# Setup of the second stage's weights moved from GpSimd and VectorE to ScalarE, and a new order of every engine's loop

### What does this kernel compute?

```python
# L0, 16 heads of 16
q = relu(x @ Wq + bq); k = relu(c @ Wk + bk); v = relu(c @ Wv + bv)
scores = where(query_mask, q @ k.T / sqrt(16), 1e-9)
x = layernorm(softmax(scores) @ v + x) * gamma + beta
# L1 part 1, Mamba2 block, 8 heads of 64, state 128
zxbcdt = rms(x, norm_w) @ in_proj_w              # 256 -> 1288
z, xBC, dt = split(zxbcdt)                       # 512, 768, 8
dt = softplus(dt + dt_bias)
xBC = silu(conv_b + causal_conv4(xBC, conv_w))
xh, Bm, Cm = split(xBC)                          # 512, 128, 128
h_t = h_{t-1} * exp(dt * A) + dt * xh * Bm;  y_t = h_t . Cm    # scan over 128 tokens
y = y + D_skip * xh
x = x + rms(y * silu(z), gnorm_w) @ out_proj_w
# L1 part 2, 8 heads of 32
q = ln(x) @ Wq1; k = c @ Wk1; v = c @ Wv1
out = x + softmax(q @ k.T / sqrt(32) + padding) @ v @ Wo
```

### Which lines change?

The scaling and rounding of the in-projection's weights goes to ScalarE, which writes the rounded parts `wnh` and `wdt` directly from the raw weights with a scale per partition (`scaled`, at its step 5). VectorE makes the rests in one operation each (`win_low`), with the scale applied again in the operation. The eight identities become one broadcast copy on ScalarE; the scaling of `wout` and `wq1` is done there as well, at step 6 (`scaled_later`). GpSimd has none of it left. The order of the pieces is new on every engine, with new lags (the first pieces on PE come at step 4 in place of 1), two more steps, and a new list of banks. The pieces themselves are the same. PE's order, the setup and the parts of other lists that matter:

```diff
-STEPS = NG + 9
+STEPS = NG + 11
...
-                if s == 4:
+                if s == 6:
...
-                dec_in(s - 7, 1)
-                dec_in(s - 7, 0)
-                load_m(s - 4)
-                load_c(s - 4)
-                store(s - 9)
-                load_u(s - 6)
-                load_t(s - 5)
-                load_x(s - 3)
-                dec_out(s - 6)
+                load_t(s - 7)
+                dec_in(s - 9, 1)
+                load_x(s - 5)
+                load_c(s - 5)
+                dec_out(s - 8)
+                store(s - 11)
+                load_m(s - 5)
+                load_u(s - 7)
+                dec_in(s - 8, 0)
...
-                tn(s - 2, 0)
-                nt(s - 3, 0)
-                ht(s - 5, 1)
-                y(s - 4, 0)
-                sT(s - 2, 0)
-                q1(s - 5, 0)
-                q1(s - 5, 1)
-                bx(s - 4, 1)
-                gm(s - 4, 1)
-                dp(s - 3, 0)
-                tn(s - 2, 1)
-                sC(s - 5, 0)
-                av(s - 2, 0)
-                av(s - 2, 1)
-                av(s - 2, 2)
-                cp(s - 3, 0)
-                y(s - 4, 1)
-                cp(s - 3, 1)
-                av(s - 2, 3)
-                k1(s - 3, 0)
-                k1(s - 3, 1)
-                o(s - 4, 0)
-                tC(s - 5, 0)
-                q(s - 1, 0)
-                ot(s - 2, 0)
-                cp(s - 3, 2)
-                sT(s - 2, 1)
-                cp(s - 3, 3)
-                bd(s - 3, 0)
-                cp(s - 3, 4)
-                q(s - 1, 1)
-                z(s - 3, 0)
-                av(s - 2, 4)
-                av(s - 2, 5)
-                av(s - 2, 6)
-                tC(s - 5, 1)
-                av(s - 2, 7)
-                cp(s - 3, 5)
-                tC(s - 5, 2)
-                k(s - 1, 0)
-                ot(s - 2, 1)
-                k(s - 1, 1)
-                o(s - 4, 1)
-                sA(s - 1, 0)
-                tC(s - 5, 3)
-                z(s - 3, 1)
-                oC(s - 5, 0)
-                oC(s - 5, 1)
-                v(s - 1, 0)
-                bx(s - 3, 0)
-                sA(s - 1, 1)
-                v1(s - 3, 0)
-                ht(s - 4, 0)
-                gm(s - 3, 0)
-                wp(s - 5, 0)
+                sT(s - 6, 0)
+                y(s - 8, 1)
+                tC(s - 9, 3)
+                cp(s - 7, 0)
+                dp(s - 7, 0)
+                q(s - 5, 1)
+                cp(s - 7, 1)
+                av(s - 6, 0)
+                av(s - 6, 1)
+                oC(s - 9, 0)
+                av(s - 6, 2)
+                oC(s - 9, 1)
+                av(s - 6, 3)
+                tn(s - 6, 1)
+                o(s - 8, 1)
+                ot(s - 6, 0)
+                cp(s - 7, 2)
+                ht(s - 8, 0)
+                cp(s - 7, 3)
+                sT(s - 6, 1)
+                bd(s - 7, 0)
+                cp(s - 7, 4)
+                z(s - 7, 0)
+                av(s - 6, 4)
+                av(s - 6, 5)
+                av(s - 6, 6)
+                av(s - 6, 7)
+                ht(s - 8, 1)
+                cp(s - 7, 5)
+                q1(s - 8, 0)
+                q1(s - 8, 1)
+                ot(s - 6, 1)
+                k1(s - 6, 0)
+                sC(s - 8, 0)
+                wp(s - 9, 0)
+                v(s - 5, 0)
+                bx(s - 7, 0)
+                k1(s - 6, 1)
+                gm(s - 7, 0)
+                tC(s - 8, 0)
+                z(s - 7, 1)
+                sA(s - 5, 0)
+                y(s - 7, 0)
+                tC(s - 8, 1)
+                k(s - 4, 0)
+                k(s - 4, 1)
+                q(s - 4, 0)
+                sA(s - 5, 1)
+                bx(s - 7, 1)
+                tC(s - 8, 2)
+                tn(s - 5, 0)
+                v1(s - 6, 0)
+                gm(s - 7, 1)
+                nt(s - 6, 0)
+                o(s - 7, 0)
...
-                        e.wait_ge(z_id8, 8)
+                        e.wait_ge(z_id8, 1)
...
                 e.tensor_scalar(kb[:, i, :], pc[:, 2:4], par[:, i:i + 1], None, ALU.mult).then_inc(z_sq, 1)
+            e.tensor_scalar(pz[:, :], pc[:, 4:6], 0.5, None, ALU.mult).then_inc(z_pz, 1)
             e.wait_ge(d_wv, 16)
             e.tensor_copy(wvh[:, :, :], wv_f).then_inc(z_hi, 1)
             e.wait_ge(d_row, 32)
             parts(bvr[:, :], 256, vbias[:, :], 0.25)
+            e.tensor_scalar(keep[:, :], mrow[:, :], 0.0, None, ALU.is_equal).then_inc(z_sq, 1)
             e.wait_ge(z_v, 1)
+            e.wait_ge(z_sq, 4)
             e.tensor_scalar(onesr[:, :], ident[:, :], 0.0, 1.0, ALU.mult, ALU.add).then_inc(z_oh, 1)
 
-            def late():
+            def win_low():
                 e.wait_ge(z_lo, 3)
-                e.wait_ge(z_wz, 4)
+                e.wait_ge(z_pz, 1)
                 for k in range(2):
-                    step(e.tensor_copy(wnh[:, k, :], stage[k][:, 0:1280]))
-                    for i in range(2):
-                        step(e.tensor_copy(wdt[:, k, i, 0:8], stage[k][:, 1280:1288]))
-                    e.tensor_tensor(wdt[:, k, 0, 8:16], stage[k][:, 1280:1288], wdt[:, k, 0, 0:8].bitcast(F32), ALU.subtract)
-                    step(e.tensor_scalar(wdt[:, k, 1, 8:16], stage[k][:, 1280:1288], 0.0, None, ALU.mult))
-                    e.tensor_tensor(wnl[:, k, :], stage[k][:, 0:1280], wnh[:, k, :].bitcast(F32), ALU.subtract).then_inc(z_split, 1)
-                e.tensor_scalar(keep[:, :], mrow[:, :], 0.0, None, ALU.is_equal).then_inc(z_sq, 1)
+                    e.wait_ge(z_wh, k + 1)
+                    for lo, hi, c in ((0, 512, pz[:, k:k + 1]), (512, 1280, pc[:, 4 + k:5 + k])):
+                        e.scalar_tensor_tensor(out=wnl[:, k, lo:hi], in0=stage[k][:, lo:hi], scalar=c,
+                                               in1=wnh[:, k, lo:hi].bitcast(F32), op0=ALU.mult, op1=ALU.subtract)
+                    e.scalar_tensor_tensor(out=wdt[:, k, 0, 8:16], in0=stage[k][:, 1280:1288], scalar=pc[:, 4 + k:5 + k],
+                                           in1=wdt[:, k, 0, 0:8].bitcast(F32), op0=ALU.mult, op1=ALU.subtract)
+                    e.tensor_scalar(wdt[:, k, 1, 8:16], stage[k][:, 1280:1288], 0.0, None, ALU.mult).then_inc(z_split, 1)
+
+            def masks():
                 step(e.tensor_scalar(negm[:, :], mrow[:, :], 0.0, -1.0e9, ALU.not_equal, ALU.mult))
                 parts(negm[:, :], 128, maskb[:, :], 1.0)
                 e.wait_ge(z_ea, 1)
                 step(e.tensor_scalar(negA[:, :], negA[:, :], -1.0, None, ALU.mult))
-                e.wait_ge(z_split, 2)
-                e.wait_ge(z_sq, 4)
 
             for s in range(STEPS):
-                if s == 2:
-                    late()
+                if s == 5:
+                    win_low()
+                if s == 5:
+                    masks()
...
+                mA(s - 4, 0)
+                mA(s - 4, 1)
+                mA(s - 4, 2)
+                yd(s - 6, 0)
+                xs(s - 5, 1)
+                mA(s - 4, 3)
+                x2(s - 5, 1)
+                nm(s - 4, 0)
+                mA(s - 4, 4)
+                mA(s - 4, 5)
+                mA(s - 4, 6)
+                mA(s - 4, 7)
...
+
+            def scaled():
+                e.wait_ge(d_small, 16 * 4)
+                e.activation(cw[:, :, :], cw[:, :, :], ACT.Copy, scale=0.5).then_inc(z_cw, 1)
+                e.wait_ge(d_win, 32)
+                e.wait_ge(z_pz, 1)
+                for k in range(2):
+                    for lo, hi, c in ((0, 512, pz[:, k:k + 1]), (512, 1280, pc[:, 4 + k:5 + k])):
+                        e.activation(wnh[:, k, lo:hi], stage[k][:, lo:hi], ACT.Copy, scale=c)
+                    for i in range(2):
+                        op = e.activation(wdt[:, k, i, 0:8], stage[k][:, 1280:1288], ACT.Copy, scale=pc[:, 4 + k:5 + k])
+                    op.then_inc(z_wh, 1)
+
+                e.activation(id8[:, :, :], ident[:, :].unsqueeze(1).to_broadcast([128, 8, 128]), ACT.Copy).then_inc(z_id8, 1)
+
+            def scaled_later():
+                e.wait_ge(d_wout, 16)
+                for k in range(4):
+                    e.activation(wout[:, k, :], wout[:, k, :], ACT.Copy, scale=pc[:, 6 + k:7 + k]).then_inc(z_wo2, 1)
+                e.wait_ge(d_wq1, 16)
+                for k in range(2):
+                    e.activation(wq1[:, k, :], wq1u[:, k, :], ACT.Copy, scale=pc[:, 10 + k:11 + k]).then_inc(z_wq1, 1)
+
             for s in range(STEPS):
+                if s == 5:
+                    scaled()
+                if s == 6:
+                    scaled_later()
+                de(s - 7, 2)
+                ac(s - 7, 1)
+                qe(s - 5, 1)
+                dq(s - 7, 0)
+                th(s - 7, 0)
+                oT(s - 9, 0)
+                oa(s - 6, 0)
+                th(s - 7, 1)
+                v1e(s - 7, 0)
...
-            def late():
-                e.wait_ge(d_small, 16 * 4)
```

(316 more changed lines are left out.)

### Where does the old version spend its time?

How to read it: one execution, slowest core, us unless ns; L and a number is a source line. 1 busy time by engine, 2 the same in 40 slices (tenths; PEclk the granted TensorE clock), 3 DMA queues, 4 the chain that set the end, 5 groups by cost and what they waited for, 6 DMA issues and landing times. The chain is left out here.

```text
span 1473.7 us, 42007 instructions
## 1 busy us (share of the span) xinstructions
PE 1379.9 (94%) x15112; PEld 1175.2 (80%) x15112; DVE 1238.6 (84%) x3050; ACT 1097.1 (74%) x3300; POOL 922.4 (63%) x1125
## 2 busy tenths in 40 slices
PE   3789999999999999999999999999999999999986
PEld 2677888888888888888888888888888888888774
DVE  6389898888898888889888888888888988888892
ACT  2466888777788777778877778877777887777764
POOL 4445757666666666676766666666667676665663
PEclk8699999999999999999999999999999999999997
DMA  5021121122111112212202111211221220211110
GB/s 183 16 62 62 41 70 70 31 69 70 50 62 69 52 48 70 69 42 70 70 30 69 70 51 60 70 49 51 70 70 41 70 70 31 69 62 52 43 40 15
DMA packets 41132, 86.91 MB, mean 59 GB/s; under 512 B 5728, under 2 KB 10976, under 8 KB 40928
## 3 DMA queue, kind: packets, MB, share of 16 engines
q1 hardware_dynamic: 39632, 81.96, 17.1%
q10 hardware_dynamic: 1296, 2.27, 0.4%
HBM read 75.53 MB, written 8.68 MB: 57 GB/s over the span
## 5 line engine op out<-in xcount | busy, mean ns | idle before, releaser
L848 DVE SCALAR_TENSOR_TENSOR ACC<-bank,cw,ACC 128x250 f32<-128x250 f32 (+2 forms) x576 | 271.2, 472 | 25.2 <-ACT ACC L1278 19.2
L1518 POOL TENSOR_TENSOR Y<-Y,SZ 128x512 f32<-128x512 f32 x64 | 140.6, 2197 | 202.2 <-DVE Y L900 202.2
L294 PE MATMUL bank<-xnT,wnl 128*128 128x256 f32 x640 | 202.1, 316 | 1.5 <-ACT PC L1351 0.7
L1188 ACT ACTIVATE PTA<-bank 128x512 f32<-128x512 f32 x256 | 136.3, 603 | 80.1 <-PE bank L391 80.1
L1351 ACT ACTIVATE PC<-bank,stc 128x128 f32<-128x128 f32 x512 | 183.0, 415 | 7.3 <-DVE stc L957 4.8
L294 PE MATMUL bank<-xnL,wnh 128*128 128x256 f32 x640 | 179.5, 280 | 0.0
L294 PE MATMUL bank<-xnT,wnh 128*128 128x256 f32 x640 | 179.3, 280 | 0.0
L707 DVE TENSOR_REDUCE sta<-bank 128x4 f32<-128x512 f32 x256 | 165.7, 679 | 4.2 <-PE bank L354 4.2
L872 DVE TENSOR_TENSOR_SCAN L<-DB,id 128x1024 f32<-128x1024 f32 x64 | 146.1, 2283 | 0.0
L294 PEld LDWEIGHTS bank<-xnT,wnl 128*128 128x128 f32 x640 | 121.0, 189 | 29.4 <-issue 26.2
L1548 POOL TENSOR_TENSOR PC<-PC,stc 128x512 f32<-128x512 f32 x128 | 133.3, 1042 | 10.3 <-DVE stc L964 10.3
(11 more groups left out here) (182 smaller groups left out, 4264.5 us busy)
## 6 DMA issues: line engine op xcount, KB each, us to landing
DB<-dec_scratch SPq DMA_DIRECT2D x64, 512.0 KB, 4.8
xT<-in_xT SPq DMA_DIRECT2D x32, 256.0 KB, 4.2
cT<-in_cT SPq DMA_DIRECT2D x32, 256.0 KB, 5.1
xt<-in_xt SPq DMA_DIRECT2D x32, 256.0 KB, 3.2
cU<-in_cT SPq DMA_DIRECT2D x32, 256.0 KB, 2.7
out_x<-X SPq DMA_DIRECT2D x32, 256.0 KB, 2.0
QM<-qm_rows SPq DMA_DIRECT2D x32, 128.0 KB, 4.9
XC<-in_win ACTq DMA_DIRECT2D x2, 644.0 KB, 9.1
```

What stands on the lines that cost most here:

```text
L294: mm = e.matmul(t[:, c0:c0 + T], wt[:, k, m:m + 128], x[:, k, :], start=(n == 0), stop=(n == 5))
L848: e.scalar_tensor_tensor(out=w, in0=t[:, 0:T].rearrange("p (b t) -> p b t", b=NB)[:, :, 0:125 + k], scalar=cw[:, c, k:k + 1], in1=w, op0=A ...
L1188: e.activation(PTA[n % 4][:, :, :], t[:, :].rearrange("p (i k) -> p i k", i=4), ACT.Exp).then_inc(s_eA, 1)
L1518: e.tensor_tensor(cv(Y[b][:, :]), cv(Y[b][:, :]), SZ[:, :, b * 128:(b + 1) * 128], ALU.mult).then_inc(s_ga, 1)
```

### How fast was the old version?

| what | value |
|---|---|
| device time, median | 1472.45 us |
| profiled execution, its own time | 1475.54 us |
| its span | 1473.7 us, 42007 instructions |
| PE matmuls busy | 1379.9 us, 94% |
| VectorE (DVE) busy | 1238.6 us, 84% |
| ScalarE (ACT) busy | 1097.1 us, 74% |
| GpSimd (POOL) busy | 922.4 us, 63% |
| in-projection and others, three fp32r parts (L294), each 640 matmuls from xnT, xnL | 202.1, 179.5, 179.3 us |
| convolution taps on DVE (L848) x576 | 271.2 us |

### What was expected?

TensorE (PE) was taken to bound the kernel, busy 291.09 of 300 us in the middle. From 1472.5 us, minus 33 (1.1 per group over 30 groups), minus 5 at the start, plus 3 for drain: 1437 us, range 1413 to 1466.

### Faster or slower?

The edit saved 2.3% of the run time.

The changed kernel takes 1439.95 us (1438.09 to 1440.89), the one before in the same rounds 1473.07 us: a ratio of 0.9774, interval 0.9757 to 0.9791, 33 us or 2.3% faster. The prediction was 1437 us, with a range of 1413 to 1466.

A forecast was written before the change was run, and what follows sets the result against it.

The forecast's parts named there:

- The price of an excursion: PE, each group: 0.2 us per excursion (entering 0.11, leaving taken as equal); ten become seven, 0.6 us per group less.
- PE's 0.90 us wait for xh: Transposes of xh on PE, waiting for ScalarE each step: moved behind probabilities-with-values matmuls, 0.9 us of wait goes.
- 0.4 us of new waits: PE, each group: 0.4 us of new waits come, as VectorE and ScalarE are busy and reordered too.
- 1.1 us per group: Middle of the kernel: net saving from fewer excursions and changed waits, 33 us over 30 groups.
- 5 us saved at the start: Start: first reductions go ahead of VectorE's shortened second-stage weight work, which first scores awaited 9.96 us; 5 us net saved.
- 3 us lost at the end: End of the kernel: a longer drain, with two more mostly empty pipeline steps, costs 3 us.
- the prediction's estimate of 5 us for this work: Start, ScalarE: about 5 us of new work ahead of the second query projection's eviction, part of it hidden behind transfers.
- The other side: New VectorE and ScalarE orders: PE waits 1.8 us per group, not 1.3; fill and drain 12 us longer; 1481 us; slower 0.10.

### Why the total came out, and which steps of it did not

**Main cause.** Most of the gain is a shorter step of the loop, 43.50 to 42.23 us per group, of the 37.4 us by which the two spans differ, 33.0 lie between groups 4 and 30. Of the 1.27 us, 1.22 are PE's own time: the same matmuls in an order with fewer changes between full-width ones and those of 32 rows, 32 columns or 64 columns. A step had ten excursions from full width (runs of narrow matmuls between full-width ones) and five runs of 32 columns; the changed one has seven and two. The test is the changed kernel with two more excursions, its run of 32-column matmuls cut in three by full-width pieces and nothing else moved: PE busy went up by 0.67 us per group, no wait was added, and the kernel took 1458.5 us in place of 1439.95. The other direction agrees in sign and is smaller: three excursions and two 32-column runs fewer in the kernel before took 0.56 us per group of work away, gave 0.31 us back as waiting, and left it 5.5 us faster. The Trainium skill, TensorEngine Tiling (Array Packing), Tiling Modes, says that a change of tiling mode drains TensorE. The trace agrees that a change costs time: 0.10 us ahead of a run of 32-column matmuls, 0.12 at its end, 0.11 behind it.

**The price of an excursion was too small.** The prediction took 0.11 us on entering, the same for leaving, and 3 x 0.2 = 0.6 us per group. Entering was right (0.11), leaving was near it (0.10). It left out the end of the narrow run itself, 0.12 to 0.14 us for runs of 32 columns. Three fewer excursions at 0.2 and three fewer such runs at 0.14 give 1.0 us; the measured 1.2 has 0.2 us more, which lies in many small differences between neighbours and was not tested by a run.

**The waits were sized wrongly.** It held that PE's 0.90 us wait for xh would go and 0.4 us of new waits would come. The first happened: the transposes of xh wait no more. But PE's idle time per group hardly moved, 1.28 to 1.23 us, since a new wait of 1.06 us stands at the first transposes of PC. The chain is in the trace of the kernel after (start us, us, engine line op):

```profile
926.04 0.17 DVE L965 RECIPROCAL stc<-stc 128x4 f32<-128x4 f32 x1
926.12 2.26 DVE L873 TENSOR_TENSOR_SCAN L<-DB,id 128x1024 f32<-128x1024 f32 x1
926.29 2.93 POOL L1581 TENSOR_TENSOR PC<-PC,stc 128x512 f32<-128x512 f32 x1 [1.88 <-DVE stc L965]
...
929.36 0.63 PE L398 MATMUL bank<-ident,PC 128*128 128x128 f32 x4 [1.06 <-POOL PC L1581]
```

The new order puts VectorE's scan directly behind the reciprocal that GpSimd waits for. GpSimd's multiply starts 0.17 us into the scan and takes 2.93 us, where its median is 1.037 (shortest/median/longest in ns, 400 to 1300 us, before and then after):

```profile
L1548 POOL TENSOR_TENSOR PC<-PC,stc x84: 1032/1042/1055, 415.6 to 1298.4; 128x512 f32<-128x512 f32 x84
L1581 POOL TENSOR_TENSOR PC<-PC,stc x84: 1031/1037/2931, 418.4 to 1280.4; 128x512 f32<-128x512 f32 x84
```

In the kernel before none of these 84 multiplies starts during a scan, and none takes over 1.06 us. After, 21 of the 84 do, one per step, and each of them takes 2.93 us; the other 63 take 1.03 to 1.04. With a projection put ahead of these transposes on PE, and the multiply still at 2.93 us, the wait vanished, 0.54 us came back at another place, and the kernel took 1425.5 us. So the new wait cost the change about 14 us that this one swap could get back. No run took the scan away from the multiply. The two errors of the sum, 0.6 us of work too little and 0.5 us of waiting too little, nearly cancelled: 1.1 us per group were predicted, 1.27 measured. That part of the close total is luck.

**Start and end.** 5 us saved at the start and 3 us lost at the end were predicted, 2 us net; the trace has 4.8 saved by group 4 and 0.4 lost behind group 30, 4.4 us net. Why the longer drain did not come was not tested. The figure for the start came out, its parts did not. The first: the new setup alone in the old order made the kernel 12.7 us faster (1461.7 us), and group 4's sT, its scores for the exponentials, came 10.7 us earlier. The second: the new order has lost about 6 us of that already ahead of the first sT of all, which starts at 37.85 us in the kernel before, at 29.75 with the new setup alone and at 36.13 in the changed kernel. Two things stand in front of it that the new setup alone does not have: about 6 us of PE's work on group 1, done largely at 1.2 GHz, and ScalarE's scaling ahead of the second query eviction. No run told them apart. The rows of the second:

```profile
20.28 0.71 ACT L1396 ACTIVATE wnh<-XC,pz 128x512 fp32r<-128x512 f32 x1
20.89 0.93 ACT L1396 ACTIVATE wnh<-XC,pc 128x768 fp32r<-128x768 f32 x1
...
22.71 0.93 ACT L1396 ACTIVATE wnh<-XC,pc 128x768 fp32r<-128x768 f32 x1
...
23.92 1.05 ACT L1401 ACTIVATE id<-ident 128x1024 bf16<-128x1024 f32 x1
24.86 0.46 ACT L1149 ACTIVATE QT<-bank,pc 128x256 f32<-128x256 f32 x1
```

From 20.28 to 24.86 are 4.6 us; the prediction's estimate of 5 us for this work was close.

**A term that the prediction did not have: PE's clock at the start.** Over the first three stretches of 40 us the granted clock is 0.79, 0.74 and 0.91 before, and 0.91, 0.87 and 1.00 after. With the new setup alone the executions took 1467.5 to 1468.5 us at a granted clock of 0.983 to 0.984 over the whole span, and 1459.2 to 1460.7 us at 0.991 to 0.992; the kernel before took 1470.9 to 1473.1 us at 0.983 to 0.984. So a part of what is saved at the start goes with work done at 2.4 in place of 1.2 GHz; no run held the clock fixed, and how large the part is in the changed kernel (0.983 to 0.987, against 0.979 to 0.984 before) was not separated.

**The other side.** The way to a slower kernel that the prediction named, new orders that make PE wait 1.8 us per group, did not come: PE waits 1.23. But its mechanism is real: 1.2 us of new waits came, as much as went, and the 1.22 us less work was what was left over.

### What carries over to other kernels?

When an engine is over 95% busy, compare how many instructions it gets done per stretch and the time from start to start of neighbours, not its busy share: here the share stood at 97% while the step lost 3%. On PE, put matmuls of the same array shape, or at least narrow ones, side by side (here av with oC, y with sT and sA), and price each excursion at all three places, ahead of the run, at its end and behind it; then look at what each moved piece will wait for, as saving three excursions in the old order gave 0.56 us of work and took 0.31 back as waiting. Here the new order moved waits and removed hardly any (1.28 to 1.23 us per group), so price the new order's longest wait before the next change.

### What did the runs show of the hardware that was not expected?

A GpSimd operation that starts during VectorE's scan (2.26 to 2.28 us) ends 0.4 to 1.1 us after the scan does. In the kernel before it hit, among others, the power of one column:

```profile
917.43 2.63 POOL L1491 TENSOR_TENSOR stn<-stn,mhalf 128x1 f32<-128x1 f32 x1
...
920.34 0.55 POOL L1491 TENSOR_TENSOR stn<-stn,mhalf 128x1 f32<-128x1 f32 x1
```

The scan ran from 917.41 to 919.69. From 400 to 1300 us these operations of GpSimd start during a scan, and the durations inside and outside do not overlap:

| operation of GpSimd | kernel | started during a scan | started outside one |
|---|---|---|---|
| power, one column | before | 20 (4 of them up to 0.05 us ahead of its start), median 2.63 us | 20, 0.55 us |
| Y's multiply | before | 21, 3.12 us | 21, 1.27 us |
| PC's multiply | after | 21, 2.93 us | 63, 1.03 us |
| XH's multiply | after | 21, 2.39 us | 21, 1.04 us |

The Trainium skill, SBUF — State Buffer, SBUF: two separate sides, says that a VectorE operation with two inputs in SBUF and a GpSimd operation that reads SBUF use a shared pair of ports, that the first to start holds it for its whole length, and that the other blocks. The rows agree where the scan was first. The new order changed whom it hits: in the middle Y's multiply went from a mean of 2.20 to 1.28 us, PC's from 1.04 to 1.51, XH's from 1.04 to 1.71. GpSimd does not bound the kernel, but PC's multiply feeds PE, and there it costs the 1.06 us.

Entering full width costs the same 0.10 us for the slower float32 matmuls: by the medians of the middle steps, the eight of v1 take 1.83 us behind sA (32 rows) in the kernel before and 1.73 us behind a full-width transpose in the kernel after; what follows them is full-width in both.
